# Routed experts of a two-branch layer in two passes, and a new layout of the steps beside the attention

## The chip, the cores and the metric

The kernel runs on one core of one Trainium2 chip. The metric is device time in microseconds, the median of several executions. Engines are called TensorE (PE, with its weight load PEld), VectorE (DVE), ScalarE (ACT), GpSimd (POOL) and SyncE (SP, which here only issues DMAs).

## The reference, cut to what matters

The input x is 8 batches of 512 tokens by 128 features. After a layer norm (xn) two branches are added to x. The first is a linear attention: 16 heads of width 8, rotary embedding, elu + 1, a decayed running state, an output projection and an RMS norm. The second is softmax attention with 16 query and 4 key/value heads of width 64, followed by routed experts:

```python
xn = _layernorm(x)
# branch 1: _L0_attn_ref(xn): S = b*S + k v^T along the tokens, y = q S / q z, projection, norm
# branch 2:
h = xn + attention(rmsnorm(xn, g1), wq, wk, wv, wo)      # causal, 16 heads
xf = rmsnorm(h, g2)
vals, idx = top_k(xf @ router_w + router_b, 2)           # 8 experts
scores = softmax(vals)
pos = cumsum(cumsum(one_hot(idx), axis=0), axis=1)       # counts over ALL tokens in order
emask = one_hot(idx) * (pos < 512)                       # capacity
m = max over the two of the expert ids that fit          # one expert per token
y = (gelu((xf @ w2[m]) * (xf @ w1[m]))) @ w3[m]          # w1, w2: 128x256, w3: 256x128
ffn = h + sum over k of (y where it fits, else xf) * scores[k]
out = x + branch1 + ffn
```

The counts run over all 4,096 tokens, so the routing of a batch needs the counts of the batches ahead of it.

## The kernel before, in words

**Bodies.** One attention batch after the other is worked off. A body is the program of one batch: 16 heads, and for each head eight places at which side steps may stand. `body_steps` writes this order by hand: `put(n, at, (kind, rel, i))` places step `kind` of batch b + rel at place `at` of head n, and all five engines walk the same list and emit their own part of each step. `run_bodies` calls it with -1 (a prologue, in which only steps of the first batch stand), 0 to 7, and 8 (an epilogue with the leftovers of the last batch). `Order` counts the semaphores from the list.

**The attention.** For a head, M makes the scores of a query tile (three matmuls, L764 to L766) into one of three banks, VectorE takes their negated maximum (L1164), ScalarE the exponential with its sum (X, L1007), TensorE transposes (S, L779) and ScalarE copies them out (L1019), V multiplies with the values for a pair of heads (L792), VectorE scales with the reciprocal (L1177), WO projects (L802). M of a head is issued two heads ahead of its S. Q and K project queries and keys (L723 to L725); VectorE multiplies with cosine and sine (L1339, L1340); SyncE swaps halves by four DMAs (L569); GpSimd adds (QR and KR, L651); ScalarE rounds (QH and KH, L1053); GpSimd takes the remainder (QL and KL, L643); SyncE then copies rows to qs (four DMAs, L576 to L579) or kh and klo (eight DMAs, L588, L589). Pair i of Q serves heads 2i and 2i + 1, and M of the first of them waits for the rows.

**The linear attention.** LV makes the values, SyncE stores them to v_rows (L561), and LW, issued by ScalarE's queue (L1044), reads them back copied over partitions into lin_area (2,048 KB). LK, LS and LO (GpSimd, VectorE, GpSimd) build and read the state; LP, LA, EE, LE, LB, LR, Z* are its other steps, CN and LY* its end.

**The routing.** For batch b - 1 in body b: H1 adds the attention to xn (L1317), H1S sums squares, GpSimd takes the root (L704), H1R scales with it and with g2 on VectorE into row_out (L1327, in body 1 to 8 after the scatter of the batch before), XF transposes (L880), LG makes the logits and the first choice (L885, L1346), G2 the second, G3 the running counts (L1364 to L1369, VectorE), PC the positions, P2 and P3 the chosen expert and its counts, RA, RK, RB, R2 the shares, the slots and the rows (L1426, L1431), SC scatters the 512 rows to DRAM by four indirect DMAs of GpSimd (L661), into regions by expert.

**Empty rows.** A tile that an expert doesn't fill must hold rows that change nothing. In body 0 step D, which stands in every head, stores 15 pieces of six tiles (L654).

**The experts.** After the last body, VectorE works out from the counts which expert each of 40 tiles of 128 rows belongs to (L1440 to L1461), SyncE loads a tile after a read of its place into a register (L606 ff.), and ten rounds of four tiles run as a pipeline: transpose (L924), one 128x512 product (L932), ScalarE's copy (L1085), VectorE's product (L1468), GELU (L1091), transpose (L942), copy (L1475), second product (L954), sum with the row (L1481), and an indirect store by GpSimd (L713). w_down is loaded at the start of body 8 by SyncE and the first product waits for both weights:

```python
            pe.wait_ge(s_act_end, 1)
            pe.wait_ge(s_expert, 1)
            pe.wait_ge(s_wexp, 32)
```

## Time and profile before

| what | before |
|---|---|
| median of 3 runs | 1099.11 us (1095.81 to 1101.91) |
| the profiled execution's own time | 1097.44 us |
| its span in the profile | 1095.6 us |
| mean granted TensorE clock, of full speed | 0.933 |
| busy: PE, DVE, ACT, POOL | 893.5, 837.8, 620.9, 583.8 us |
| instructions: PE, DVE, ACT, POOL | 6130, 1978, 1759, 566 |

A busy time is the union of an engine's instructions. The ends of matmuls are modelled, so a PE that is busy isn't PE at its peak. A row of the timeline gives in brackets how long the engine had been idle and what released it.

### The profile page before, as it was taken

To read this page: it belongs to the slowest core of one execution; us is meant where nothing else is said; L and a number is where in the kernel's file an instruction comes from. 1 tells how busy PE (TensorE), PEld (TensorE's weight loads), DVE (VectorE), ACT (ScalarE), POOL (GpSimd) and SP (SyncE) were. 2 spreads that over 40 slices of the span, in tenths; PEclk is the share of its full clock that TensorE was granted. 3 is DMA by queue.
4 is the path that set the end of the run, shared out by engine and by line. 5 is a ranking of instruction groups with operands and counts; after the bars stand their busy time and mean duration, and the time that the engine had idled before them with its cause. 6 is when DMAs were issued, how large, how long until landed. Compare 5 with 4: busy or idle time off the path is not lost.

```text
span 1095.6 us, 19747 instructions
## 1 busy us (share of the span) xinstructions
PE 893.5 (82%) x6130; PEld 666.3 (61%) x6130; DVE 837.8 (76%) x1978; ACT 620.9 (57%) x1759; POOL 583.8 (53%) x566
## 2 busy tenths in 40 slices
PE   2459879799889988899889998999899698942993
PEld 1347647666666666676667676667666576631662
DVE  3248857999789878998899789978898679743562
ACT  1237646576566656675668556756666556601550
POOL 1337664476536744575467547645675447421255
PEclk9579899999989999999989999999899899965997
DMA  4486655624373246424733473347334642222420
GB/s 151 114 233 194 184 173 136 153 49 98 102 162 75 71 108 161 96 69 102 179 77 88 96 182 79 84 100 166 92 76 99 154 101 59 86 69 73 109 83 28
DMA packets 67127, 123.58 MB, mean 113 GB/s; under 512 B 14210, under 2 KB 24708, under 8 KB 65744
## 3 DMA queue, kind: packets, MB, share of 16 engines
q1 hardware_dynamic: 59936, 87.32, 32.1%
q10 hardware_dynamic: 1152, 16.78, 7.0%
q0 software_dynamic: 5936, 18.22, 4.8%
q8 instruction: 51, 0.84, 0.3%
q14 instruction: 52, 0.43, 0.1%
HBM read 30.65 MB, written 20.83 MB: 47 GB/s over the span
## 4 chain that ended last, share of the span: by engine, by line
PE 35%; DVE 18%; SPq 13%; DMA 12%; issue 10%; POOL 8%; ACT 3%; POOLq 0%; DVEq 0%; ACTq 0%
DMA r_swap<-r_sin 6%; SPq L569 5%; PE bank L792 5%; PE bank L779 5%; PE bank L764 3%; PE bank L932 3%; DVE negm L1164 3%; PE bank L765 3%; PE bank L802 2%; POOL rot L651 2%; SPq L588 2%; PE bank L723 2%; DMA klo<-row_l 2%; DVE row_out L1327 2%; SPq L589 2%
## 5 line engine op out<-in xcount | busy, mean ns | idle before, releaser
L1007 ACT ACTIVATE p_area<-bank,negm 128x128 f32<-128x128 f32 (+3 forms) x512 | 270.5, 529 | 176.4 <-DVE negm L1164 174.1
L764 PE MATMUL bank<-kh,qs 128*128 128x128 f32 (+3 forms) x512 | 206.5, 403 | 98.7 <-ACT p_area L1007 41.4
L1164 DVE TENSOR_REDUCE negm<-bank 128x1 f32<-128x128 f32 (+3 forms) x512 | 237.3, 477 | 53.8 <-PE bank L766 51.8
L1019 ACT ACTIVATE pt<-bank 128x384 f32<-128x384 f32 (+1 forms) x384 | 201.9, 526 | 95.2 <-PE bank L779 93.8
L779 PE MATMUL bank<-c_all,p_area 128*128 128x128 f32 x1280 | 211.9, 282 | 2.0 <-ACT pt L1019 2.0
L764 PEld LDWEIGHTS bank<-kh,qs 128*128 128x128 f32 x512 | 101.1, 197 | 135.3 <-ACT p_area L1007 72.5
L651 POOL TENSOR_TENSOR rot<-rot,r_swap 128x512 f32<-128x512 f32 x80 | 106.4, 1330 | 140.9 <-DMA r_swap<-r_sin 139.3
L765 PE MATMUL bank<-klo,qs 128*128 128x128 f32 (+3 forms) x512 | 169.7, 331 | 0.0
L669 POOL COPY rden_q<-rden 128x256 f32<-128x256 f32 x128 | 59.0, 461 | 194.9 <-DVE rden L1169 193.1
L792 PE MATMUL bank<-pt,v 128*64 128x512 f32 (+3 forms) x1024 | 152.0, 439 | 1.3 <-ACT v L989 1.3
L779 PEld LDWEIGHTS bank<-c_all,p_area 128*128 128x128 f32 x1280 | 145.5, 146 | 9.8 <-ACT pt L1019 3.3
L766 PE MATMUL bank<-cb 128*128 128x128 bf16 x512 | 120.7, 236 | 0.0
L643 POOL TENSOR_TENSOR row_l<-rot,row_h 128x512 fp32r<-128x512 f32 x80 | 113.2, 1419 | 13.8 <-ACT row_h L1053 13.8
L792 PEld LDWEIGHTS bank<-pt,v 128*64 128x64 f32 x1024 | 69.1, 137 | 73.6 <-issue 56.9
L1007 ACT ACTIVATION_READ_ACCUMULATOR p_area<-bank,negm 128x1 f32 x512 | 104.6, 204 | 0.0
L765 PEld LDWEIGHTS bank<-klo,qs 128*128 128x128 f32 x512 | 102.1, 199 | 2.3
L1187 DVE TENSOR_TENSOR_SCAN lin_area<-beta_w,lin_area 128x512 f32<-128x512 f32 x64 | 102.6, 1604 | 0.0
L697 POOL TENSOR_TENSOR lin_area<-lin_area,qk_l 128x512 f32<-128x512 f32 x64 | 90.8, 1423 | 0.0
L766 PEld LDWEIGHTS bank<-cb 128*128 128x128 bf16 x512 | 50.6, 99 | 63.7 <-issue 57.6
L1053 ACT ACTIVATE row_h<-rot 128x512 fp32r<-128x512 f32 x80 | 50.2, 628 | 62.5 <-POOL rot L651 62.4
L692 POOL TENSOR_TENSOR lin_area<-lin_area,qk_l 128x512 f32<-128x512 f32 x64 | 84.8, 1335 | 0.0
L1339 DVE TENSOR_TENSOR rot<-bank,c_all 128x512 f32<-128x512 f32 x80 | 54.5, 682 | 30.1 <-POOL row_l L643 20.8
(212 smaller groups left out, 1633.4 us busy)
## 6 DMA issues: line engine op xcount, KB each, us to landing
r_swap<-r_sin SPq DMA_DIRECT2D x320, 64.0 KB, 2.0
qs<-row_h SPq DMA_DIRECT2D x128, 128.0 KB, 2.3
qs<-row_l SPq DMA_DIRECT2D x128, 128.0 KB, 2.4
lin_area<-v_rows ACTq DMA_DIRECT2D x8, 2048.0 KB, 13.5
sorted_rows<-empty_row POOLq DMA_DIRECT2D x15, 774.0 KB, 5.7
kh<-row_h SPq DMA_DIRECT2D x64, 128.0 KB, 2.4
klo<-row_l SPq DMA_DIRECT2D x64, 128.0 KB, 2.4
p_area<-sorted_rows SPq DMA_DIRECT2D x29, 129.0 KB, 2.1
```

The lines of the kernel that those rows point to most:

```text
L643: nc.gpsimd.tensor_tensor(row_l[:, r, :], rot[:, r, :], row_h[:, r, :], ALU.subtract).then_inc(s_low, 1)
L651: nc.gpsimd.tensor_tensor(rot[:, r, :], rot[:, r, :], r_swap[:, r, :], ALU.add).then_inc(s_rot, 1)
L697: nc.gpsimd.tensor_tensor(mine, mine, ql, ALU.mult).then_inc(s_seen, 1)
L764: nc.tensor.matmul(bk[:, 0:w], tile(qs[:, n % NQ, :], qt), kh[:, n // G, 0:w], start=True, stop=False)
L765: nc.tensor.matmul(bk[:, 0:w], tile(qs[:, n % NQ, :], qt), klo[:, n // G, 0:w], start=False, stop=False)
L766: nc.tensor.matmul(bk[:, w - P:w], ident_b, mask_qk_b, start=False, stop=True).then_inc(s_sc, 1)
L779: last = nc.tensor.transpose(bk[:, o:o + P], prob[:, n % NH, QOFF[qt] + j * P:QOFF[qt] + (j + 1) * P], const("ident"))
L792: last = nc.tensor.matmul(bk[a * HD:(a + 1) * HD, j * P:], v1[:, j * HKV + h, :], pt[:, (2 * i + a) % NH, POFF[j]:POFF[j] + T - P * j], st ...
L1007: nc.scalar.activation(prob[:, n % NH, QOFF[qt]:QOFF[qt] + w], score_bank[scored(b, rel, n, qt)][:, 0:w], ACT.Exp, bias=negm[:, n % NH, qt ...
L1019: nc.scalar.activation(pt[:, n % NH, POFF[js[0]]:POFF[js[0]] + w], turn_bank[(n * 3 + piece) % 2][:, 0:w], ACT.Copy).then_inc(s_p, 1)
L1164: v.tensor_reduce(negm[:, n % NH, qt:qt + 1], score_bank[scored(b, rel, n, qt)][:, 0:(qt + 1) * P], AX.X, ALU.max, negate=True).then_inc(s ...
L1187: v.tensor_tensor_scan(mine, beta_w[:, :], seen[:, i, :] if kind == "LS" else kl, 0.0, ALU.mult, ALU.add).then_inc(s_scan, 1)
```

## The change

1. **Two passes.** The 39 tiles (40 before) go in two passes. When body 7 has routed batch 6, only full tiles are named: 20 of them, five rounds (EARLY). Their rounds stand between the routing steps of batch 7 in body 8: round 0 at HG, 1 at PC, 2 at RA, 3 and 4 and the emptying of the pipeline at SC. The other 19 tiles are named at the end of the routing and run after it. Products now turn through three banks instead of four, the transposes use one bank, and w_down has its own semaphore, which only the first output waits for. ScalarE issues its load. SyncE reads the four places of a round into registers ahead of its four loads.
2. **Empty rows** are stored in 45 pieces, 44 of two tiles and one of one, one in each head of bodies 0, 1 and (13) 2, and each scatter of these bodies waits for its body's pieces.
3. **Routing spread over engines.** The scaling with the root goes to ScalarE (H1R), that with g2 to GpSimd (HG, one 128x512 operation), the running counts of G3 (six operations) and P3 (five) to GpSimd; P2 is shorter by three operations.
4. **The layout.** Nearly all `put` lines have other places. LW moves from head 1 to head 2, QL of pair 2 and of pair 3 in front of it.

The core of the diff:

```diff
-NS = -(-(B * NT + E - 1) // SG) * SG
-NG = NS // SG
+NS = B * NT + E - 1
+NG = -(-NS // SG)
+EARLY = 5
+NE = EARLY * SG
-NFILL, FILL = 15, 6
+FILLS = [(r + a, 2) for a in range(0, MOST, 2) for r in REGION]
+FILLS = FILLS[:2 * HQ] + [(REGION[0] + a, 2) for a in range(MOST, B * NT, 2)] + [(SPARE, 1)]
...
-    put(0, 4, ("LV", 0, 0), ("QL", 0, 2), ("BX", 0, 0), ("LN", 1, 0))
-    put(1, 1, ("LW", 0, 0))
-    put(1, 5, ("QL", 0, 3))
+    put(0, 5, ("QL", 0, 3))
+    put(1, 2, ("LV", 0, 0), ("QH", 0, 4))
+    put(2, 0, ("LW", 0, 0))
+    put(14, 7, ("QL", 1, 2), ("LY", 0, 0))
...
+        def rounds(which, kind):
+            if which != B:
+                return ()
+            return {"H1S": (-1,), "HG": (0,), "PC": (1,), "RA": (2,), "SC": (3, 4, 5, 6)}.get(kind, ())
...
+            sp.wait_ge(s_expert, 1)
+            for i in range(EARLY):
+                at_ = fetch(i)
+                if i == 0:
+                    sp.wait_ge(s_scat, 16 * (B - 1) * NT)
+                if i < NH:
+                    sp.wait_ge(s_tr, 3 * (HQ * B - NH + 1 + i))
+                else:
+                    sp.wait_ge(s_wo, HQ // 2 * B)
+                load(i, at_)
+            sp.wait_ge(s_expert, 2)
+            for i in range(EARLY, NG):
+                at_ = fetch(i)
+                if i == EARLY:
+                    sp.wait_ge(s_scat, 16 * B * NT)
+                load(i, at_)
...
-                    if kind == "D" and which == 0 and 1 <= i <= NFILL:
+                    if kind == "D" and (b + rel) * HQ + i < len(FILLS):
...
+                    if kind == "G3":
+                        pool.wait_ge(s_top, at("top", "G2", rel, 0))
+                        nc.gpsimd.tensor_tensor(tk[:, 0, :, 0], mx[:, 1, :], mx[:, 0, :], ALU.subtract).then_inc(s_dif, 1)
+                        nc.gpsimd.tensor_copy(ohc[:, 0], carry[:, :, :])
...
+                    if kind == "HG":
+                        pool.wait_ge(s_scaled, at("scaled", "H1R", rel, 0))
+                        nc.gpsimd.tensor_tensor(xf, xf, row("g2").unsqueeze(1).to_broadcast([P, NT, D]), ALU.mult).then_inc(s_xf, 1)
...
+            def expert_round(i, first, end):
+                for pair in range(2):
+                    if first <= i < end:
+                        for k in range(2 * pair, min(2 * pair + 2, size(i))):
+                            factor(i, k)
+                    if first < i <= end:
+                        turn_hidden(i - 1, pair)
+                if i + 1 < end:
+                    turn_tokens(i + 1)
+                if first <= i - 2 < end:
+                    outputs(i - 2)
...
+                        if early < 0:
+                            act.wait_ge(s_wo, HQ // 2 * B - 1)
+                            act.dma_start(wdown[:, :, :, :], w_down.rearrange("e (c p) n -> p e c n", p=P)).then_inc(s_wdown, 16)
+                            tokens(0)
...
+                    elif kind == "H1R":
+                        for n in range(NT):
+                            last = nc.scalar.activation(xf[:, n, :], h1[:, n, :], ACT.Copy, scale=st[:, 7, n:n + 1])
```

**SyncE at the start of body 0.** qs are the query rows that scores read, v_rows the store that LW reads back. Before:

```order
L569 DMA r_swap<-r_sin 32x512 x4
L561 DMA v_rows<-r_m 128x512
L576 DMA qs<-row_h 64x512
L577 DMA qs<-row_l 64x512
L578 DMA qs<-row_l 64x512
L579 DMA qs<-row_h 64x512
L569 DMA r_swap<-r_sin 32x512 x4
L576 DMA qs<-row_h 64x512
L577 DMA qs<-row_l 64x512
L578 DMA qs<-row_l 64x512
L579 DMA qs<-row_h 64x512
```

and with the change:

```order
L581 DMA r_swap<-r_sin 32x512 x4
L588 DMA qs<-row_h 64x512
L589 DMA qs<-row_l 64x512
L590 DMA qs<-row_l 64x512
L591 DMA qs<-row_h 64x512
L573 DMA v_rows<-r_m 128x512
L581 DMA r_swap<-r_sin 32x512 x4
L588 DMA qs<-row_h 64x512
L589 DMA qs<-row_l 64x512
L590 DMA qs<-row_l 64x512
L591 DMA qs<-row_h 64x512
```

Before, the store of v_rows stands ahead of the row copies of pairs 2 and 3; now both pairs are ahead of it, and what follows is K of the second key group and pair 4.

**TensorE at the end of the last batch's attention.** L802, now L932, is WO; L880, now L1010, is XF; L811 is the experts' first product. Before:

```order
L802 MATMUL bank<-wout,oT 128x128 x4
L880 MATMUL bank<-c_all,row_out 128x128 x4
L885 MATMUL bank<-wrt,atT 128x8 x4
L891 MATMUL bank<-oh,c_all 128x64
L893 MATMUL bank<-ohc,c_all 128x64
L899 MATMUL bank<-pick,c_all 128x32
L901 MATMUL bank<-pickc,c_all 128x32
L908 MATMUL bank<-pcarry,c_all 128x8
```

and with the change:

```order
L811 ISA
L811 MATMUL bank<-lin_area,xn 128x512
L796 MATMUL bank<-c_all,p_area 128x128 x4
L1010 MATMUL bank<-c_all,row_out 128x128 x4
L1015 MATMUL bank<-wrt,atT 128x8 x4
L807 TENSOR_LOAD expert
L807 ISA x2
```

The first two rows are the last of four products of round 0. The transpose and the logits of the routing now stand behind these four and behind the transposes of round 1.

**VectorE at the same place.** L1317, now L1475, is H1; L1214 is the experts' product. Before:

```order
L1317 TENSOR_TENSOR h<-xres,bank 128x512 [waits s_wo,s_la]
L1142 SCALAR_TENSOR_TENSOR sq,st<-h 128x128 [waits s_chain]
L1142 SCALAR_TENSOR_TENSOR sq,st<-h 128x128 x3
L1145 TENSOR_SCALAR st<-st 128x4 [waits s_chain]
L1327 SCALAR_TENSOR_TENSOR row_out<-h,st,rows_sb 128x128 [waits s_rstd,s_scat,s_var]
L1327 SCALAR_TENSOR_TENSOR row_out<-h,st,rows_sb 128x128 x3
L1346 TENSOR_TENSOR lg<-bank,rows_sb 128x32 [waits s_fill,s_xf]
```

and with the change:

```order
L1475 TENSOR_TENSOR h<-xres,bank 128x512 [waits s_wo,s_la]
L1297 SCALAR_TENSOR_TENSOR sq,st<-h 128x128 [waits s_chain]
L1297 SCALAR_TENSOR_TENSOR sq,st<-h 128x128 x3
L1300 TENSOR_SCALAR st<-st 128x4 [waits s_chain]
L1214 TENSOR_TENSOR r_m<-bank,r_a 128x256 [waits s_ehc,s_var]
L1214 TENSOR_TENSOR r_m<-bank,r_a 128x256 [waits s_ehc] x3
L1497 TENSOR_TENSOR lg<-bank,rows_sb 128x32 [waits s_dif,s_fill,s_var]
```

The scaling by the root has gone from VectorE, and the logits (L1346, now L1497) stand behind four products of round 0.

## Rows read from the trace of the kernel before

**Rows 1.** The page, part 1: busy time, share of the span, instructions

```profile
PE 893.5 (82%) x6130; PEld 666.3 (61%) x6130; DVE 837.8 (76%) x1978; ACT 620.9 (57%) x1759; POOL 583.8 (53%) x566
```

**Rows 2.** Windows: us, busy PE, PEld, DVE, ACT, POOL, clock, DMA share, GB/s

```profile
60.00:77.00 17.00, 4.20 (x24) 3.00 (x23) 6.13 (x14) 4.27 (x14) 3.80 (x5) 0.74 1.01 288
77.00:179.00 102.00, 89.15 (x612) 67.46 (x611) 69.25 (x134) 61.24 (x177) 64.52 (x64) 0.91 0.58 171
545.00:657.00 112.00, 101.67 (x722) 76.73 (x721) 98.65 (x234) 72.92 (x208) 65.67 (x64) 0.97 0.46 110
856.00:965.00 109.00, 93.22 (x676) 68.70 (x673) 82.76 (x196) 64.93 (x187) 55.05 (x54) 0.95 0.38 99
968.00:1006.00 38.00, 5.99 (x25) 5.33 (x26) 16.47 (x80) 0.80 (x2) 5.91 (x6) 0.52 0.21 64
1022.00:1073.00 51.00, 51.00 (x283) 35.72 (x282) 31.00 (x76) 27.09 (x71) 27.33 (x28) 1.00 0.31 86
```

**Rows 3.** Timeline: start, duration, engine; broadcasts, the row copies, the scores behind them

```profile
59.10 0.60 ACTq L1044 DMA_DIRECT2D lin_area<-v_rows  x1
...
61.63 0.97 SPq L579 DMA_DIRECT2D qs<-row_h  x1
...
76.69 0.44 PE L764 MATMUL bank<-kh,qs 128*128 128x128 f32 x1 [12.80 <-issue]
...
863.71 0.52 ACTq L1044 DMA_DIRECT2D lin_area<-v_rows  x1
...
877.24 0.45 PE L764 MATMUL bank<-kh,qs 128*128 128x128 f32 x1 [9.04 <-issue]
```

**Rows 4.** The page, part 6: DMA issues, KB each, median us to landing

```profile
lin_area<-v_rows ACTq DMA_DIRECT2D x8, 2048.0 KB, 13.5
sorted_rows<-empty_row POOLq DMA_DIRECT2D x15, 774.0 KB, 5.7
```

**Rows 5.** Timeline, VectorE: two successive routing scalings, so one body

```profile
546.77 3.39 DVE L1327 SCALAR_TENSOR_TENSOR row_out<-h,st,rows_sb 128x128 f32<-128x128 f32 x4
...
659.24 3.31 DVE L1327 SCALAR_TENSOR_TENSOR row_out<-h,st,rows_sb 128x128 f32<-128x128 f32 x4
```

**Rows 6.** Waits of TensorE, 545 to 657 us: total, times, longest

```profile
PE bank L764 <- ACT p_area L1007: 3.6, 4, 1.6
PE bank L880 <- DVE r_sin L1340: 2.4, 1, 2.4
```

**Rows 7.** Groups on VectorE, whole run: busy us, mean ns, idle before

```profile
L1327 DVE SCALAR_TENSOR_TENSOR row_out<-h,st,rows_sb 128x128 f32<-128x128 f32 x32 | 21.6, 733 | 5.0 <-DMA sorted_rows<-row_out,slot 5.0
...
L1367 DVE TENSOR_TENSOR ohc<-ohc,oh 128x16 f32<-128x16 f32 x16 | 17.1, 1070 | 0.5
...
L1368 DVE TENSOR_TENSOR carry<-ohc,oh 128x16 f32<-128x16 f32 x8 | 8.6, 1069 | 0.3
```

**Rows 8.** Timeline, VectorE: the last batch's routing

```profile
967.38 0.69 DVE L1317 TENSOR_TENSOR h<-xres,bank 128x512 f32<-128x512 f32 x1 [1.32 <-PE bank L802]
...
974.32 1.14 DVE L1327 SCALAR_TENSOR_TENSOR row_out<-h,st,rows_sb 128x128 f32<-128x128 f32 x4 [4.99 <-DMA sorted_rows<-row_out,slot]
...
982.46 0.38 DVE L1367 TENSOR_TENSOR ohc<-ohc,oh 128x16 f32<-128x16 f32 x2
...
990.91 0.69 DVE L1431 TENSOR_TENSOR row_out<-yl,row_out 128x512 f32<-128x512 f32 x1
```

**Rows 9.** Small and mid operations on GpSimd: ns minimum, median, maximum; first, last start

```profile
L704 POOL TENSOR_TENSOR st<-st,half x32: 1006/1017/1270, 5.5 to 969.5; 128x4 f32<-128x4 f32 x32
...
L669 POOL COPY rden_q<-rden x128: 386/397/1328, 49.4 to 956.5; 128x256 f32<-128x256 f32 x128
```

**Rows 10.** Timeline: the experts' start, their last sum, the last store

```profile
1005.46 1.12 PE L924 MATMUL bank<-c_all,p_area 128*128 128x128 f32 x4 [16.62 <-DMA p_area<-sorted_rows]
...
1079.93 1.13 DVE L1481 SCALAR_TENSOR_TENSOR p_area<-bank,p_area 128x128 f32<-128x128 f32 x4 [2.23 <-PE bank L954]
...
1088.47 0.98 POOL L713 DMA_INDIRECT out<-p_area  x1 [0.30 <-issue]
```

More of the change, by code:

```diff
@@ new lines, in turn_hidden @@
+            def turn_hidden(i, pair):
+                if i * 2 + pair > 0:
+                    pe.wait_ge(s_ehtc, i * 2 + pair)
+                for k in range(2 * pair, min(2 * pair + 2, size(i))):
+                    pe.wait_ge(s_ehg, i * SG + k + 1)
+                    for c in range(2):
+                        last = nc.tensor.transpose(bank[4][:, (k % 2) * HID + c * P:(k % 2) * HID + (c + 1) * P],
+                                                   ehg[i % 2][:, k, c * P:(c + 1) * P], const("ident"))
+                last.then_inc(s_eht, 1)
@@ L733, in body @@
                 for kind, rel, i in order.steps[which]:
+                    for early in rounds(which, kind):
+                        if early < 0:
+                            turn_tokens(0)
+                        else:
+                            expert_round(early, 0, EARLY)
                     if (kind, rel, i) in ring:
@@ L1159, in body @@
                     kind, rel, i = step
+                    for early in rounds(which, kind):
+                        if early >= 0:
+                            expert_round(early, 0, EARLY)
                     bk = side_bank[ring[step][0]] if step in ring else None
```

554 lines of the change are left out of this document (285 added, 269 removed), and 4 rows, old and new, of the table COUNTED.

## The prediction

> **What bounds the kernel now.** I read the page's shares first, then the windows of single stages, then what ends the idle time inside them. Over the whole run TensorE is busy for 82%, VectorE for 76% and GpSimd for 53% [rows 1]; no engine is full, so the question is what each stage waits for.
>
> The windows show four kinds of stage [rows 2]. Inside a steady body (545 to 657 us, one of six that look alike) TensorE is busy for 101.67 of 112 us and VectorE for 98.65: both near full, and one body takes 112.5 us from one routing scaling to the next (659.24 - 546.77) [rows 5]. TensorE's largest wait there is for the exponentials, 3.6 us, and the second is a transpose of the routing, 2.4 us [rows 6]. In the first body there is a hole: from 60 to 77 us TensorE is busy for 4.20 of 17 us while the DMA share is 1.01 at 288 GB/s. Then the last body, 109 us. Then a routing tail: from 968 to 1006 us TensorE is busy for 5.99 of 38 us, at a granted clock of 0.52, which is mostly the lower level of 1.2 GHz; it had had almost nothing to do before. Last, the experts: from 1022 to 1073 us TensorE is busy without a gap, at full clock.
>
> **The change part by part.** The sum is made against the profiled execution, 1097.44 us (span 1095.6), which lies 1.67 us under the median of the runs, 1099.11.
>
> *a. The hole in the first body.* The broadcast LW is issued at 59.10 us, and row copies of query pair 2 are still being issued at 61.63; the next head's scores wait until 76.69, after 12.80 us of idle [rows 3]. One broadcast moves 2,048 KB in 13.5 us, and a piece of empty rows is 774 KB [rows 4], so the two together fill all DMA engines. In the new order the copies of pairs 2 and 3 are ahead of the store that LW reads, and LW itself stands most of a head later. The rows behind it (K of the second group, pair 4) serve heads 8 and up, whose scores are six heads away, some 40 us at a sixteenth of 112 us per head. So the 12.8 us go. The rest of that body (77 to 179) has 89.15 us busy of 102, 87%, against 91% in the steady body, worth 3.4 us; the empty rows there shrink from 11.6 to 4.1 MB, and I give 1.5 of these. **-14 us** (bounds 0 and -17).
>
> *b. The same hole in the last body.* There LW is issued at 863.71 and scores start at 877.24 after 9.04 us of idle [rows 3]. **-9 us** (0 to -9).
>
> *c. The load of VectorE.* The scaling of H1R took 21.6 us in the run, the chained counts of G3 17.1 and 8.6 [rows 7]: 47.3 us, 5.9 per batch. Some ten smaller operations go too (the rest of G3, the copies and sums of P3, three of P2); the nearest rows are 0.19 us (0.38 for two) in the tail, where GpSimd rests [rows 8], and 1.07 us in the mean [rows 7], so between 1.9 and 10.7 us; I take 3.4, near the lower end, because most of them aren't behind a chain there. Together VectorE loses about 9.3 us of 98.65. What that is worth in time: the last body is the nearest row. There VectorE has 82.76 us and TensorE 93.22; less its hole it takes 100 us, 12.5 less than a steady body, with 8.5 less on TensorE and 15.9 less on VectorE. So beyond what TensorE lost, 4 us came for 15.9 of VectorE, or a quarter; 9.3 gives 2.3. I add 2.2 for the transpose that no longer waits (2.4 us in rows 6; the new layout puts XF two heads behind the scaling). -4.5 us per body, for six steady bodies -27, and -3 in the last. ScalarE gets four scalings of the kind that its idle share of 35% (72.92 busy of 112) hides, GpSimd one 128x512 product and eleven small operations. Their price there no row shows; the ends are 0.4 us (a 128x256 copy) and 1.02 us (a root of four elements) [rows 9]; with 0.4 it is 4.4 us and with 1.02 us 11.2 us on an engine that is busy for 65.67 of 112, so they lie beside other work, if in front of nothing urgent. **-30 us** (0 to -9 per body, so 0 to -60).
>
> *d. Empty rows in bodies 1 and 2.* 7.3 MB move there now: 29 pieces of 258 KB. A piece is a third of one that took 5.7 us to land [rows 4], in a body whose DMA share is 0.46 [rows 2]. Each issue is one more GpSimd operation ahead of the copy of the reciprocals in each head. **+3 us** (0 to +8).
>
> *e. Naming the early tiles in body 7.* Some twenty small VectorE operations between the routing of batch 6 and the last value products: 20 times about 0.2 us (the tail's 0.19, rows 8) is 4 us, partly where VectorE has nothing else. **+2 us** (0 to +5).
>
> *f. The tail.* Times from H1 of the last batch, at 967.38. Before, R2 begins at +23.5 (990.91), the first transpose of the experts at +38.1 (1005.46), the last sum ends at +113.7 (1079.93 + 1.13), the last store is issued at +121, and the span ends at +128 [rows 8, 10]. Ten rounds and the filling of the pipeline took 75.6 us, near 6.6 per round and 9 for the ends. With the change round 0 can start when its tiles are there. They wait for the scatter of batch 6, which also held the scaling back until 974.32, for 4.99 us [rows 8]; with a load behind it, +10. XF stands behind round 0 on TensorE, and VectorE's logits behind its products. So rounds 0, 1 and 2 lie in series with the routing: 3 x 6.6 = 19.8 us, of which I let 3 be hidden by waits of the old chain. R2 then comes at +40. Naming takes about 5 us of VectorE, in which products stand still; rounds 3 and 4 and the emptying 13.2 + 5, to +63. Scatter and loads of the late tiles (14.5 us before, from 990.91 to 1005.46) are covered by that. Five rounds with new ends, 33 - 1 + 9 = 41, end at +104 instead of +113.7, and the stores follow as before. **-8 us**, with a bit off for half clock in early rounds (bounds: all idle of 32 us filled, -32; nothing hidden and the early rounds at the lower clock, +15).
>
> Sum: -14 - 9 - 30 + 3 + 2 - 8 = -56, so 1041.4 in this execution's scale, and **1043 us** against the median of the runs.
>
> **A rule against part c.** The small counts show the port: two of them took 0.38 us in the tail [rows 8], but one takes 1.07 us in the mean in the bodies, where GpSimd works [rows 7]. The Trainium skill, Perfetto Trace Analysis, section Optimizing Scalar/DVE Operations, says that VectorE and GpSimd share a read port and that offloading between the two might not help. By that the sum would lack part c's gain from VectorE; the row agrees that there is contention, and it doesn't say whether moving the operation ends it.
>
> **The rivals.**
> - *Relief of VectorE is worth nothing* (0.18). The moved work comes back as longer waits of the remaining VectorE operations on GpSimd. For it: 1.07 against 0.19 us. Against it: ScalarE takes the largest part, and the operation that VectorE waited in is itself gone. Time: 1043 + 27 = 1070.
> - *The tail gains nothing or loses* (0.15). Rounds stand in the path of the routing and run at the lower clock, as TensorE had after its rest (0.52 in rows 2). Part f is then +10: 1061.
> - *The holes move and don't close* (0.07). LW now meets the copies of K and swaps that are later late. Parts a and b give 3 of 23: 1063.
> - *More than that* (0.14). VectorE is the true pacemaker, a body falls by 9 us instead of 4.5 (-27 more), and the tail hides two thirds of its idle (-12 more): about 1004.
> - *Slower than before* (0.06): GpSimd becomes the bound. With 1.02 us for each small operation [rows 9], GpSimd gets 12.6 us in every body and 14 more in bodies 1 and 2, and since its steps run in order, query rows behind them come late to the scores. This decides from the point where a body grows by 4 us instead of shrinking by 4.5. With +7 per body over seven, +49, and the rest unchanged (-14 - 9 + 3 + 2 - 8): about 1122. Against it: 65.67 + 12.6 is still under 80 of 112.
> - That the change doesn't do what it says I leave out: the orders show it.
>
> **How the numbers follow.** My forecast gets 0.40, with its own range of 1025 to 1058. The likeliest is 1043. Downwards the range reaches to 1008, which leaves half of the fourth rival out; upwards it takes in the first three, to 1078. About 0.17 is left outside. A measurement of this kernel can tell about 0.5%, 5.5 us. All cases but the fifth are faster by more than that; I leave 0.04 for a mixture that cancels: faster 0.90, same 0.04, slower 0.06.
>
> **What would show it.** Right: no idle of TensorE over 5 us for a new head's scores near 60 and 860 us; a steady body of 107 to 109 us, VectorE busy for about 90 us in it; the empty rows in three bodies without new waits for row copies; TensorE over half busy in the 38 us that follow H1; the span's end 115 to 125 us after the last H1 instead of 128. Wrong: a steady body of 112 us or more, the negated maxima waiting behind GpSimd, the GpSimd operations of G3 near 1 us each, or the early rounds ending later than 70 us behind H1.

## The result, and the profile after

| | before | changed |
|---|---|---|
| median | 1100.51 us (1095.81 to 1107.09, 4 runs) | 1029.54 us (1028.55 to 1031.70, 4 runs) |
| ratio, 95% interval | | 0.9354 (0.9302 to 0.9406) |
| profiled execution, span | 1097.44, 1095.6 us | 1028.55, 1026.7 us |
| mean granted clock | 0.933 | 0.952 |

The changed kernel is faster by 6.5%. Between the two profiled executions 68.9 us are gone, 13 more than the 56 that were forecast. Page of the changed kernel, part 1 (before: [rows 1]):

```profile
PE 880.3 (86%) x6123; PEld 656.1 (64%) x6123; DVE 818.3 (80%) x1861; ACT 627.7 (61%) x1792; POOL 646.9 (63%) x691
```

VectorE lost 117 instructions but only 19.5 us of its 837.8; GpSimd gained 63.1 us. Windows of the changed kernel (columns as in [rows 2]): the old hole in the first body, a steady body, the last body, and three stretches of the tail:

```profile
60.00:77.00 17.00, 15.18 (x92) 11.16 (x89) 12.84 (x32) 12.28 (x35) 10.25 (x11) 0.90 0.73 184
582.00:689.00 107.00, 99.67 (x726) 75.59 (x725) 95.30 (x217) 73.78 (x213) 73.50 (x76) 0.97 0.48 115
797.00:897.00 100.00, 90.24 (x648) 67.45 (x647) 79.44 (x195) 65.12 (x188) 55.74 (x63) 0.95 0.38 99
902.00:940.00 38.00, 23.31 (x94) 14.04 (x94) 13.48 (x48) 16.17 (x37) 4.34 (x13) 0.78 0.32 93
940.00:964.00 24.00, 16.10 (x72) 10.86 (x72) 16.64 (x59) 6.32 (x17) 12.30 (x13) 0.86 0.33 96
964.00:1012.00 48.00, 37.55 (x207) 25.86 (x207) 22.05 (x57) 16.06 (x43) 24.13 (x25) 1.00 0.19 56
```

From 60 to 77 us TensorE is busy for 15.18 us instead of 4.20. A steady body keeps TensorE's work and VectorE falls from 98.65 to 95.30 us. In the tail TensorE is busy for 23.31 of the first 38 us instead of 5.99, at a granted clock of 0.78 instead of 0.52; and still the tail is hardly shorter, as the rows on VectorE show (last H1, last R2, last sums):

```profile
902.04 0.69 DVE L1475 TENSOR_TENSOR h<-xres,bank 128x512 f32<-128x512 f32 x1 [1.32 <-PE bank L932]
...
944.31 0.69 DVE L1571 TENSOR_TENSOR row_out<-yl,row_out 128x512 f32<-128x512 f32 x1
...
1011.50 0.87 DVE L1227 SCALAR_TENSOR_TENSOR p_area<-bank,p_area 128x128 f32<-128x128 f32 x3 [1.78 <-PE bank L835]
```

R2 starts 42.3 us behind H1 (before 23.5), and the last sum ends 110.3 behind it (before 113.7).

**Where the time went.** The start of LYR (once per body, on VectorE) marks the bodies in the timeline. The table is worked out from these rows; "first body" runs from the first negated maximum to the first LYR, "steady" is the mean of bodies 4 to 6, and the tail is counted from the last H1 to the end of the last sum. The last two columns hold R2 and that end. The labels e1 to e11 are the experiments below.

| kernel | first body | bodies 1, 2, 3 | steady | last body | R2 | last sum | median us |
|---|---|---|---|---|---|---|---|
| before | 136.4 | 113.0, 115.5, 112.6 | 111.8 | 108.7 | +23.5 | +113.7 | 1100.5 |
| changed | 112.1 | 106.7, 109.8, 100.9 | 107.2 | 100.7 | +42.3 | +110.3 | 1029.5 |
| e1 order alone | 125.2 | 112.6, 112.6, 108.4 | 110.5 | 97.9 | +19.9 | +110.9 | 1064.6 |
| e2 scaling, counts back | 113.0 | 110.0, 113.1, 106.0 | 111.0 | 101.6 | +45.1 | +111.9 | 1053.9 |
| e3 one pipeline | 113.3 | 110.1, 112.4, 101.0 | 107.7 | 99.9 | +42.0 | +105.4 | 1029.8 |
| e4 rounds behind routing | 112.5 | 107.8, 112.1, 101.2 | 107.7 | 99.8 | +27.0 | +109.1 | 1029.6 |
| e5 spread pieces alone | 124.8 | 118.4, 126.2, 115.0 | 112.9 | 110.8 | +23.3 | +113.8 | 1110.3 |
| e6 old pieces | 129.3 | 106.9, 106.6, 101.7 | 105.7 | 98.9 | +43.4 | +111.4 | 1038.6 |
| e7 counts back | 113.4 | 109.9, 110.5, 105.2 | 110.7 | 100.2 | +42.7 | +109.6 | 1050.0 |
| e8 improved | 113.4 | 106.8, 109.1, 101.7 | 107.8 | 99.5 | +27.5 | +96.0 | 1017.5 |
| e9 e8, pieces later | 109.7 | 109.8, 108.9, 108.4 | 107.4 | 99.7 | +27.7 | +95.8 | 1019.9 |
| e10 load on VectorE | 112.8 | 109.3, 112.3, 104.3 | 110.8 | 101.5 | +43.9 | +111.9 | 1049.6 |
| e11 broadcast earlier | 115.5 | 111.9, 112.5, 106.7 | 107.0 | 99.1 | +41.8 | +110.0 | 1042.2 |

Kernels with the same attention bodies (changed, e3, e4, e8) differ by up to 3.4 us in a single body, so a difference of one body counts from about 3 us, one of the steady mean from about 1.

**A smaller hole behind the broadcast.** Body 3 takes 100.9 us and bodies 4 to 6, with the same instructions, 107.2. In bodies 4 to 7 TensorE stands idle once for 4.8, 4.9, 4.5 and 4.2 us, some 14 to 15 us behind the issue of LW; in body 3 no idle is longer than 1 us. The chain in body 4 of the changed kernel, where LW is issued at 487.05 us:

```profile
499.48 1.26 POOL L685 TENSOR_TENSOR rot<-rot,r_swap 128x512 f32<-128x512 f32 x1 [6.81 <-DMA r_swap<-r_sin]
...
500.77 0.63 ACT L1161 ACTIVATE row_h<-rot 128x512 fp32r<-128x512 f32 x1 [6.19 <-POOL rot L685]
501.31 0.67 ACT L1113 ACTIVATE p_area<-bank,negm 128x512 f32<-128x512 f32 x1
...
502.12 0.69 PE L894 MATMUL bank<-kh,qs 128*128 128x384 f32 x1 [4.79 <-ACT p_area L1113]
```

and the same addition on GpSimd in body 3, where LW is issued at 386.59 us:

```profile
391.70 1.70 POOL L685 TENSOR_TENSOR rot<-rot,r_swap 128x512 f32<-128x512 f32 x1
```

The addition is KR of the second key group, and it needs four small swaps of 64 KB that SyncE issues next to LW. In body 3 the last of them is issued 0.14 us ahead of LW and lands after 2.0 us; in body 4 it is issued 0.44 us behind LW and lands after 11.8 us. ScalarE's rounding KH waits for the addition, and the exponential that TensorE needs stands behind KH in ScalarE's queue. In bodies 0 to 3 the last swap is ahead of LW by 0.14 to 0.91 us and lands after 2.0 to 3.5; in bodies 4 to 7 it is behind by 0.06 to 0.44 us and lands after 11.0 to 11.9. The steady bodies before have no idle of TensorE over 2.4 us. Body 2 varies by this wait: e3 and e4 have it there (5.8 and 6.1 us, in e4 although the swap was issued 0.32 us ahead of LW) and take 112.4 and 112.1 us, the changed kernel and e8 don't and take 109.8 and 109.1. No run moves these swaps or KH alone, so what the wait costs is read from body 3 against its neighbours: about 6 us per body.

### The profile page after: what moved, and what is told of

Read it like the earlier page. It is cut to its first block and busy times, and to the rows that moved or that the text cites. A ratio compares the mean times of both kernels' runs of the same rounds, so it can differ in the third digit from the quotient of the medians.

```text
span 1026.7 us, 19789 instructions
## 1 busy us (share of the span) xinstructions
PE 880.3 (86%) x6123; PEld 656.1 (64%) x6123; DVE 818.3 (80%) x1861; ACT 627.7 (61%) x1792; POOL 646.9 (63%) x691
## 5 line engine op out<-in xcount | busy, mean ns | idle before, releaser
L894 PE MATMUL bank<-kh,qs 128*128 128x128 f32 (+3 forms) x512 | 203.7, 398 | 59.0 <-ACT p_area L1113 39.8
L1125 ACT ACTIVATE pt<-bank 128x384 f32<-128x384 f32 (+1 forms) x384 | 203.1, 529 | 38.8 <-PE bank L909 37.5
L909 PE MATMUL bank<-c_all,p_area 128*128 128x128 f32 x1280 | 209.7, 280 | 0.2
L685 POOL TENSOR_TENSOR rot<-rot,r_swap 128x512 f32<-128x512 f32 x80 | 106.8, 1335 | 140.6 <-DMA r_swap<-r_sin 128.5
L894 PEld LDWEIGHTS bank<-kh,qs 128*128 128x128 f32 x512 | 100.2, 196 | 88.6 <-ACT p_area L1113 54.6
L677 POOL TENSOR_TENSOR row_l<-rot,row_h 128x512 fp32r<-128x512 f32 x80 | 109.8, 1373 | 15.1 <-ACT row_h L1161 14.1
L1345 DVE TENSOR_TENSOR_SCAN lin_area<-beta_w,lin_area 128x512 f32<-128x512 f32 x64 | 113.4, 1773 | 0.0
L1113 ACT ACTIVATION_READ_ACCUMULATOR p_area<-bank,negm 128x1 f32 x512 | 106.7, 208 | 0.0
L728 POOL TENSOR_TENSOR lin_area<-lin_area,qk_l 128x512 f32<-128x512 f32 x64 | 99.5, 1564 | 0.0
L733 POOL TENSOR_TENSOR lin_area<-lin_area,qk_l 128x512 f32<-128x512 f32 x64 | 88.9, 1396 | 0.0
L932 PE MATMUL bank<-wout,oT 128*128 128x128 f32 x512 | 70.1, 281 | 0.9 <-DVE oT L1335 0.9
```

Of the source, the lines that this page charges most:

```text
L677: nc.gpsimd.tensor_tensor(row_l[:, r, :], rot[:, r, :], row_h[:, r, :], ALU.subtract).then_inc(s_low, 1)
L685: nc.gpsimd.tensor_tensor(rot[:, r, :], rot[:, r, :], r_swap[:, r, :], ALU.add).then_inc(s_rot, 1)
L728: nc.gpsimd.tensor_tensor(seen[:, i, :], seen[:, i, :], kl, ALU.mult).then_inc(s_kv, 1)
L894: nc.tensor.matmul(bk[:, 0:w], tile(qs[:, n % NQ, :], qt), kh[:, n // G, 0:w], start=True, stop=False)
L909: last = nc.tensor.transpose(bk[:, o:o + P], prob[:, n % NH, QOFF[qt] + j * P:QOFF[qt] + (j + 1) * P], const("ident"))
L1113: nc.scalar.activation(prob[:, n % NH, QOFF[qt]:QOFF[qt] + w], score_bank[scored(b, rel, n, qt)][:, 0:w], ACT.Exp, bias=negm[:, n % NH, qt ...
```

## The experiments

### The order alone (e1), the relief of VectorE (e2, e7, e10)

**e1.** The kernel before with all `put` lines of the change except HG's; nothing else of the change but the one wait of XH that the new order needs.

```diff
-    put(1, 1, ("LW", 0, 0))
+    put(2, 0, ("LW", 0, 0))
...
+                        if b + rel > 0:
+                            act.wait_ge(s_fill, at("fill", "Q", rel - 1, HQ // 2 - 1))
```

> The kernel before with the new order of the steps alone: no second pass, the empty rows as before in 15 pieces in body 0, the scaling and the running counts on VectorE as before. Theory 1, the prediction's (the order closes the holes and saves the 2.2 us of XF's transpose, the rest of a steady body comes from VectorE's relief): 1100 - 14 - 9 - 7 x 2.2 = about 1062, a steady body at 110. Theory 2, the order is nearly all of it: the bodies fall as in the changed kernel (first body -24, six steady ones -6 each, last -8), 1100 - 67 = about 1033, and a steady body is at 107. Theory 3, the order alone only moves the holes: 1090 or more.

Measured: 1064.56 us, ratio 0.9696 (0.9646 to 0.9745); steady body 110.5. This is theory 1's number, but its parts are other ones: the first body gives 11.2 us, a steady body 1.3, the last body 10.8. In the first body a new hole stands in the place of the old. ScalarE's timeline of e1 (its last exponential ahead of the hole, LW, the next exponential):

```profile
65.66 0.58 ACT L1003 ACTIVATE p_area<-bank,negm 128x384 f32<-128x384 f32 x1 [0.43 <-DVE negm L1162]
...
72.94 0.60 ACTq L1042 DMA_DIRECT2D lin_area<-v_rows  x1
73.58 0.69 ACT L1003 ACTIVATE p_area<-bank,negm 128x512 f32<-128x512 f32 x1 [7.25 <-DMA v_rows<-r_m]
```

SyncE issues the store of v_rows at 66.23 us, behind pieces of 774 KB at 64.69 and 67.19; LW, which ScalarE issues and which waits for that store, follows at 72.94, and the exponential behind LW in ScalarE's queue has waited 7.25 us by then; TensorE idles for 7.38 us. In the steady bodies of e1 TensorE has the smaller wait behind LW too, for 3.3 to 3.5 us. In the changed kernel, with the small pieces, the same wait is short: the store is issued at 65.38, LW at 69.02, and the exponential behind it lost 0.52 us:

```profile
69.02 0.63 ACTq L1152 DMA_DIRECT2D lin_area<-v_rows  x1
69.69 0.69 ACT L1113 ACTIVATE p_area<-bank,negm 128x512 f32<-128x512 f32 x1 [0.52 <-DVE negm L1322]
```

**e2 and e7.** The changed kernel with the scaling and the counts back on VectorE (e2), and with the counts alone (e7).

```diff
-                        link(nc.gpsimd.tensor_tensor(ohc[:, 1], carry[:, :, :], oh[:, 0], ALU.add))
+                        link(v.tensor_tensor(ohc[:, 1], carry[:, :, :], oh[:, 0], ALU.add))
...
-                            last = nc.scalar.activation(xf[:, n, :], h1[:, n, :], ACT.Copy, scale=st[:, 7, n:n + 1])
+                            last = v.scalar_tensor_tensor(xf[:, n, :], h1[:, n, :], st[:, 7, n:n + 1], row("g2"),
+                                                          ALU.mult, ALU.mult)
```

The first pair stands for all operations of G3 and P3 that had moved; the second is in e2 alone.

> The changed kernel with the scaling (four fused operations at the place of HG) and the running counts of G3 and P3 back on VectorE. Theory 1 (VectorE's relief is worth a quarter of its load): VectorE gets some 8 us back per body, a steady body grows by 2 us, about 1045. Theory 2 (the order is nearly all): a steady body grows by under 0.7 us, 1029.5 + 5 = about 1034. Theory 3 (VectorE is the pacemaker): a steady body grows by 6 us or more, 1070 and over. In the tail the scaling now stands behind the products of round 0 on VectorE, which adds up to 3 us whatever the theory.

> The changed kernel with the running counts of G3 and P3 alone back on VectorE; the scaling stays on ScalarE and GpSimd. e2 with both back had steady bodies of 111.0 against 107.2. If VectorE's load sets the price, the counts (some 5 us of the 8 per body, since each costs 1 us there) give over half of that: +2 to +2.5 per steady body, about 1044. If the scaling is what counts (it stands in front of the routing, and TensorE waits for its transpose), the counts give under 1 per body: 1030 to 1036.

Measured: e2 1053.90 us (ratio 0.9609, 0.9533 to 0.9685), e7 1049.99 (0.9560, 0.9511 to 0.9609). Both back cost 24 us, the counts alone 20; the two intervals overlap, so what the scaling adds is not resolved. A steady body grows by 3.8 and 3.5 us. Theory 1 of e2 wanted 2, theory 3 six or more, and e7's expectation gave the counts at most 2.5: all three missed. VectorE's busy time in the whole run is 850.5 in e2 and 842.5 us in e7, against 818.3; in bodies 4 to 6 it is 4.9 and 4.0 us more per body, so a body pays for eight to nine tenths of it. The window of a steady body of e7 (110 us; to be held beside 95.30 of 107 above):

```profile
596.00:706.00 110.00, 100.75 (x721) 75.63 (x718) 98.69 (x226) 73.11 (x212) 69.84 (x64) 0.97 0.46 110
```

**e10.** The changed kernel with seven more instructions on VectorE in each body, which compute something that is not used.

```diff
+                    if kind in ("G3", "P3"):
+                        for n in range(4 if kind == "G3" else 3):
+                            v.tensor_reduce(extra[:, n:n + 1], const("cos_s"), AX.X, ALU.max)
```

> The changed kernel with seven maxima over 128x512 of a constant added on VectorE in each body, four at the place of G3 and three at that of P3, into a buffer nobody reads: about 0.68 us each by the negated maxima, 4.7 us per body, in no chain and with one input. In e7 VectorE had 4.4 us more per body and the body took 3.5 more. Theory 1 (VectorE's time sets the body's, whatever the work): 0.8 of 4.7, +3.8 per steady body, about 1057. Theory 2 (the chains of small operations and their waits are what cost, not the time): under 1.5 per steady body, 1030 to 1040. In the tail the seven add up to 4.7 us whatever the theory.

Measured: 1049.56 us, ratio 0.9511 (0.9448 to 0.9574). The group took 34.4 us in the run, 4.3 per body, and a steady body grew by 3.6 us:

```profile
L1519 DVE TENSOR_REDUCE extra<-c_all 128x1 f32<-128x512 f32 x56 | 34.4, 674 | 0.1
```

Work with no chain, no second input and no use costs 0.84 of its time. So theory 1 for the bodies: of what VectorE is given, a steady body pays eight to nine tenths, whether it is small and chained or not. The tail, which was to take 4.7 us more whatever the theory, took 1.6 (last sum at +111.9), and the time stayed 7 us under theory 1's 1057.

### The empty rows (e5, e6, e9)

**e5** puts the pieces of the change alone into the kernel before, **e6** the old 15 pieces into the changed kernel.

```diff
-NFILL, FILL = 15, 6
+FILLS = [(r + a, 2) for a in range(0, MOST, 2) for r in REGION]
+FILLS = FILLS[:2 * HQ] + [(REGION[0] + a, 2) for a in range(MOST, B * NT, 2)] + [(SPARE, 1)]
```

```diff
-FILLS = [(r + a, 2) for a in range(0, MOST, 2) for r in REGION]
-FILLS = FILLS[:2 * HQ] + [(REGION[0] + a, 2) for a in range(MOST, B * NT, 2)] + [(SPARE, 1)]
+FILLS = [(6 * q, 6) for q in range(15)]
```

> The kernel before with the empty rows alone spread over three bodies. In e1 (order alone) the first body took 125.2 us from the first maximum to LYR, before 136.4, in the changed kernel 112.1: 13 us of the first body are thus not the order's. Theory 1, that they are the empty rows': here the first body falls by 10 to 14 us (to 122 to 126), and bodies 1 and 2 grow by 0 to 2 each: about 1087. Theory 2, the prediction's (the pieces are worth 1.5 us, 3 us are given back): 1097 to 1100.

> The changed kernel with the empty rows in 15 pieces of six tiles in body 0. Theory 1: the first body grows by 11 to 13 us to about 124, bodies 1 and 2 fall by 0 to 3 each: about 1040. Theory 2: the first body grows by 1.5 us, bodies 1 and 2 fall by 3 together: 1028.

Measured: e5 1110.33 us, ratio 1.0113 (1.0078 to 1.0147), so 1.1% slower than the kernel before; e6 1038.62, ratio 0.9460 (0.9424 to 0.9495). Theory 1 has the first body right in e5, -11.6 us, and too small in e6, +17.2 instead of 11 to 13. In e6 ScalarE's wait of e1 is back: the store is issued at 68.05 us, LW at 74.77, and TensorE idles for 7.4 us behind it. That is less than half of the 17.2; the rest lies in waits of 1 to 3 us later in the body, which no run takes apart. For the bodies behind it e5 missed: they grow by 5.4 and 10.7 us instead of 0 to 2. In the old order LW is issued at 294.87 us in the third body and two pieces at 294.69 and 298.12, and the row copies of the next head are issued until 303.5. TensorE's timeline of e5 behind them, and the window:

```profile
309.92 0.45 PE L767 MATMUL bank<-kh,qs 128*128 128x128 f32 x1 [10.80 <-issue]
```

```profile
300.00:310.00 10.00, 0.08 (x1) 0.11 (x1) 1.58 (x4) 0.22 (x2) 0.00 (x0) 0.67 0.98 248
```

That is the hole of [rows 3] again, with a DMA share of 0.98. In the new order bodies 1 and 2 together are 3.0 us longer in the changed kernel than in e6, but 2.4, 6.4 and 9.0 us longer in e8, e4 and e3, whose bodies are the same. The difference holds two things. e6 has the smaller wait behind LW in these bodies (4.0 and 4.8 us) and the changed kernel hasn't: its store of v_rows, beside the pieces, takes 4.0 and 3.8 us to land there, against 2.3 in bodies 4 to 7, so LW comes later and the swaps are ahead of it. Held beside body 3, which has neither pieces nor wait (100.9 us), the pieces cost 5.8 and 8.9 us. Order and pieces are worth more together than alone: the pieces alone cost 12.8 us; on top of the rest of the change they give 9.1 by the medians of two sets of runs (1038.62 against 1029.54) and 1.1% by the ratios.

**e9.** e8 (below) with each piece one body later, none in body 0.

```diff
-                    if kind == "D" and (b + rel) * HQ + i < len(FILLS):
+                    if kind == "D" and 0 <= (b + rel - 1) * HQ + i < len(FILLS):
```

> e8 with the pieces of empty rows one body later: none in body 0, 32 tiles each in bodies 1 and 2, the rest in body 3, each still ahead of the scatter that needs them. Theory 1 (pieces in the first body cost in proportion: 11.6 MB there gave 129.3 us in e6, 4.1 MB 112.1): the first body falls by up to 9 us more, body 3 (101.7, now without pieces) grows by 1 to 2, 1010 to 1014. Theory 2 (with 4.1 MB nothing waits for them any more, since ScalarE's wait for the store of v_rows was all of it): first body 112 to 113 as in e8, and the time 1016 to 1019.

Measured: 1019.85 us, ratio 0.9235 (0.9176 to 0.9295), which can't be told from e8. Neither theory fits: the first body falls by 3.7 us instead of 9 or none, and body 3 takes 108.4 instead of 101.7, a growth of 6.7 us instead of 1 to 2. The windows of that body, changed kernel without pieces and e9 with 13:

```profile
374.00:475.00 101.00, 98.20 (x723) 73.52 (x722) 95.40 (x216) 73.86 (x213) 73.34 (x76) 1.00 0.51 122
```

```profile
374.00:482.00 108.00, 99.59 (x720) 74.12 (x719) 99.53 (x215) 73.05 (x212) 79.92 (x89) 0.98 0.55 143
```

TensorE has no wait behind LW in this body in either kernel, so the 6.7 us are the price of 13 pieces. The instructions of VectorE are the same, but it is busy for 4.1 us more, and GpSimd, which issues the pieces, for 6.6. That the pieces cost through these two engines fits what a steady body pays for VectorE's load (e10); it was not tried by itself.

### The place of LW (e11)

```diff
-    put(0, 4, ("LP", 0, 1))
+    put(0, 4, ("LP", 0, 1), ("LV", 0, 0))
-    put(1, 2, ("LV", 0, 0), ("QH", 0, 4))
+    put(1, 2, ("LW", 0, 0), ("QH", 0, 4))
-    put(2, 0, ("LW", 0, 0))
```

> The changed kernel with LV four places and LW six places earlier (LV at head 0, place 4, LW at head 1, place 2), so that the broadcast stands ahead of the row copies of pair 4 and of the keys and next to those of pair 3. Theory 1 (the place of LW against the row copies closes the hole): a wait of TensorE of 5 us or more comes back in the first 40 us of each body, worst in the first and the last, and each grows by 3 to 9 us: 1050 or more. Theory 2 (the copies of pairs 2 and 3 are ahead and the pieces are small, so LW's place is free): within 5 us of the changed kernel.

Measured: 1042.21 us, ratio 0.9432 (0.9369 to 0.9495). Neither theory in full: bodies 0 to 3 grow by 3.4, 5.2, 2.7 and 5.8 us, the steady bodies and the last not at all. The swaps say why. With LW early all four swaps of the second key group are issued behind it in every body, the last by 4.1 to 5.2 us, and that one lands after 10.1 to 11.4 us. TensorE then waits for an exponential in every body: 5.0, 4.9, 4.8 and 4.6 us in bodies 0 to 3, where the changed kernel has no such wait, and 3.8, 3.9, 5.2 and 4.0 in bodies 4 to 7, where it has 4.8, 4.9, 4.5 and 4.2. So LW's place against these swaps decides over some 5 us of a body, and the changed kernel wins them in four bodies of eight. The old hole of 9 us in the last body doesn't come back with LW early. It is not LW's place that closed it; the row copies ahead of it are the part of the order that e11 leaves alone, and no run tries them alone.

### The tail (e3, e4, e8)

**e3** runs the two passes as one pipeline.

```diff
-            return {"H1S": (-1,), "HG": (0,), "PC": (1,), "RA": (2,), "SC": (3, 4, 5, 6)}.get(kind, ())
+            return {"H1S": (-1,), "HG": (0,), "PC": (1,), "RA": (2,), "SC": (3, 4)}.get(kind, ())
...
-            turn_tokens(EARLY)
             for i in range(EARLY, NG + 2):
-                expert_round(i, EARLY, NG)
+                expert_round(i, 0, NG)
```

**e4** is e3 with all rounds behind the routing:

```diff
+            return {"H1S": (-1,), "SC": (0, 1, 2, 3, 4)}.get(kind, ())
```

> The changed kernel with the two passes run as one pipeline: round 5 follows round 4 with no emptying and refilling, everything else as it is. Theory A: the tail gained little since the pipeline is emptied and filled again; the tokens of round 5 are turned 969.8 us into the span behind the emptying although their tiles were there before; with one pipeline they come about 961, so 8 us less: about 1021. Theory B: what holds round 5 is the naming, the scatter and the loads of the late tiles, and then only 0 to 3 us go: 1027 to 1029.5.

> As e3 (one pipeline), but all rounds stand behind the routing of the last batch; only the turning of the first tokens stays in front, and the early tiles are still named in body 7 and loaded during the routing. Theory A (rounds between the routing steps delay the routing by as much as they bring forward): R2 comes 24 us behind the last H1 instead of 42, naming ends at +29, ten rounds of 6.8 us and 9 us of ends follow: last sum at +106, some 4 us worse than e3 by its theory A, about 1025. Theory B (the interleaved rounds were hidden in the routing's waits): three rounds come back in full, 20 us over e3, 1041 or more.

Measured: e3 1029.83 us (ratio 0.9357, 0.9299 to 0.9414), e4 1029.60 (0.9364, 0.9316 to 0.9412). By the medians nothing moved; within the traces, counted from the last H1, the last sum ends at +105.4 in e3 and +109.1 in e4, against +110.3. One pipeline saves 4.9 us of the 8 that theory A gave it. In these executions the last H1 comes 8.0 us (e3) and 4.8 us (e4) later than in the changed kernel, partly by the wait behind LW in body 2, so the gain is seen in the tail alone and the medians don't confirm it. e4 speaks for its theory A: with no round between the routing steps R2 comes 15 us sooner, and the end is only 3.7 us later than in e3. The first rounds cost the routing most of what they bring forward. Three rows of the changed kernel show how. ScalarE comes to the routing's scaling at 911.45 us, since the copy of the tokens, which waits for their load, stands ahead of it:

```profile
910.96 0.60 ACT L1055 ACTIVATE xn<-bank 128x512 f32<-128x512 f32 x1 [13.32 <-PE bank L796]
911.45 1.26 ACT L1177 ACTIVATE row_out<-h,st 128x128 f32<-128x128 f32 x4
```

On TensorE, eight parts of products take 5.96 us at the start of the tail, at a granted clock of 0.62, and 3.69 at full clock, so a round that is brought forward there costs more; and the naming of the late tiles holds VectorE between R2 and the products of round 3:

```profile
912.83 5.96 PE L811 MATMUL bank<-lin_area,xn 128*128 x8 [1.92 <-issue]
...
949.99 2.07 PE L811 MATMUL bank<-lin_area,xg 128*128 x2 [6.02 <-DVE r_m L1214]
...
971.81 3.69 PE L811 MATMUL bank<-lin_area,xg 128*128 x8 [1.39 <-ACT xg L1055]
```

**e8.** A version that uses these readings, its edit shown against the changed kernel: the tokens of round 0 are turned and copied behind the routing's logits (G2), round 0 stands at G3 (on ScalarE at P2, behind the exponential), round 1 at P3, the others behind the routing, and the late tiles are named behind round 2.

```diff
-            return {"H1S": (-1,), "HG": (0,), "PC": (1,), "RA": (2,), "SC": (3, 4, 5, 6)}.get(kind, ())
+            first = {"P2": (0,)} if scalar else {"G3": (0,)}
+            return {"G2": (-1,), "P3": (1,), "SC": (2, 3, 4), **first}.get(kind, ())
...
+                        if early == 2:
+                            name_tiles(link, 1)
+                            own = (s_expert, 2)
```

> Meant to beat both: one pipeline as in e3, only two rounds between the routing steps (0 while GpSimd counts in G3, 1 in P3), tokens and transposes of round 0 behind the routing's scaling and logits on ScalarE and TensorE, round 0 of ScalarE behind the exponential, so that the table is loaded once, and the late tiles named behind round 2. From e3 and e4: TensorE has 76 us of work in the tail and idles for 29 us in e3, of which 6 behind the naming, 2 on the exponential's tables and some 4 by the lower clock could go. Last sum 98 us behind the last H1 instead of 105.4 in e3 and 110.3 in the changed kernel, so about 1018. If the tail is set by the loads of the late tiles or by the routing, it stays at 105 and the time at 1025 or more.

Measured: 1017.46 us (1013.39 to 1021.34), ratio 0.9266 (0.9222 to 0.9309), 12 us under the changed kernel by the medians; the two were timed in different sets of runs, and their intervals meet at 0.930, so the trace's 14 us in the tail are the firmer evidence. R2 starts at +27.5, the last sum ends at +96.0:

```profile
904.85 0.69 DVE L1478 TENSOR_TENSOR h<-xres,bank 128x512 f32<-128x512 f32 x1 [1.32 <-PE bank L933]
...
932.35 0.69 DVE L1574 TENSOR_TENSOR row_out<-yl,row_out 128x512 f32<-128x512 f32 x1
...
1000.00 0.87 DVE L1227 SCALAR_TENSOR_TENSOR p_area<-bank,p_area 128x128 f32<-128x128 f32 x3 [1.78 <-PE bank L836]
```

TensorE's work in the 96 us is 75.64 us, the same as in e4 (75.68 of 110) and e3 (76.60 of 106); what went is idle time. Which of its four edits gave how much was not tried one by one.

## Why the prediction was right and wrong

The time came out 13 us below the forecast, inside the narrower range of its likeliest case; the sum was right in sign in every term, but sizes were off both ways, and that they came out so near is in part luck. Of the 68.9 us, the first body less the longer prologue gave 21.7 (forecast 14), bodies 1 to 6 37.5 (27 less 3), the last body 8.0 (10) and the tail 3.4 (8); 1.9 were lost between the last LYR and the last H1.

- **a, first body, -14.** Measured -24.3 from the first maximum to the first LYR, less 2.6 us that the prologue got longer. The step that failed is the value of the empty rows, given as 1.5 us. By e1 the order closes 11.2; the other 13.1 come when the pieces are small (e6 gives 17.2 back when they are large again). The forecast took the broadcast and the row copies to be the whole hole; it didn't ask who waits for the store of v_rows, and so missed that ScalarE holds the exponentials behind LW, for 7.3 us in e1 and in e6. What the rest of the 13.1 is made of stays open.
- **b, last body, -9; e, naming, +2; c there, -3.** Together -10 forecast, -8.0 measured. The order alone gives -10.8 (e1). Against e1 the changed kernel takes 2.8 us more although its VectorE has less to do: the naming runs from 887.30 to 892.31 us on VectorE, and TensorE waits 3.42 us behind it. So e is 3 to 5 us rather than 2, at the upper bound. The hole of 9.0 us is gone, but the wait behind LW stands in this body too, for 4.2 us.
- **c, steady bodies, -4.5 each.** Measured -4.6 in bodies 4 to 6, by two errors that cancel. VectorE was to lose 9.3 us per body and to give a quarter of it back, 2.3, with 2.2 for XF's transpose. It lost 3.4 (98.65 to 95.30), because operations that stayed got longer, and that little was worth nearly its full time: 3.8 us for the scaling and the counts together (e2), 3.5 for the counts (e7), while the order gave 1.3 (e1). The wait for the transpose is gone, but the order brought the smaller wait behind LW. Here the step that failed is "the rows behind it (K of the second group, pair 4) serve heads 8 and up, whose scores are six heads away": those rows had the time, but ScalarE's rounding of K, which waits for the late swap, stands in front of exponentials that are needed at once. Body 3, where the swap is in time, fell by 11.7. The quarter came from comparing a steady with the last body, which differ in more than VectorE's load. The rival "more than that", VectorE as the true pacemaker, was right in its mechanism (0.84 of what is added, e10), though its -9 wasn't reached, since the load fell so little.
- **d, pieces in bodies 1 and 2, +3.** The changed kernel against e6 gives +3.0, which is right by luck: the pieces cost 5.8 and 8.9 us in the two bodies, and the wait behind LW that they happen to prevent gives part of it back. In the old order they cost 16 (e5).
- **f, the tail, -8.** Measured -3.4 to the last sum, and e1, with one pass and all on VectorE, has -2.8. So two passes gave 0.6 us of the 8. R2 came at +42.3, as the three rounds in series at +40 had said. The failed step is the one behind it: the emptying was put at +63 and the end of the five late rounds at +104, and the sum left out that the new pass starts with the emptying in front of it. Its first transposes run at 969.83 us, +67.8, though SyncE had begun to load its tiles at 952.63, and its first products come at +69.8. With the naming in body 7 the two passes gave nothing that shows; they paid once they were one pipeline with fewer rounds in front (e8).
- **The rivals.** That VectorE's relief is worth nothing is refuted by e2 and e7; its 1070 also took away the transpose's 2.2 us per body, which don't hang on VectorE's relief. That the holes move was set too dear, 20 us with both holes open, but its mechanism, LW beside the swaps of K, is what bodies 4 to 7 show, at 4.2 to 4.9 us each. The slow rival is refuted: the operations it priced at 1.02 us took 0.19 to 0.47 us in the mean on GpSimd, 2.8 us per body in all. That the tail gains nothing or loses was nearest for the tail, though with +10 it was set too dear. By the profile's tests the body (107.2) and the span's end (124.7 behind H1) came right, VectorE's 90 us did not.

**Why VectorE's load fell so little.** Group lines of the changed kernel, VectorE (two inputs; one input, same tile), then GpSimd:

```profile
L1505 DVE TENSOR_TENSOR eq<-eq,c_all 128x32 f32<-128x32 f32 x16 | 16.2, 1014 | 0.5
...
L1530 DVE TENSOR_TENSOR emi<-em,c_all 128x64 f32<-128x64 f32 x8 | 7.2, 894 | 0.3
L1533 DVE TENSOR_REDUCE tk<-emi 128x4 f32<-128x64 f32 x8 | 1.8, 220 | 0.3
```

```profile
L743 POOL TENSOR_TENSOR ohc<-ohc,oh 128x16 f32<-128x16 f32 x16 | 4.3, 270 | 1.3
L744 POOL TENSOR_TENSOR carry<-ohc,oh 128x16 f32<-128x16 f32 x8 | 3.7, 468 | 0.6
```

The counts that took 1.07 us on VectorE [rows 7] take 0.27 and 0.47 on GpSimd. But the product with the order of ids (L1505, before L1354) went from 572 to 1014 ns, 7.0 us of the run. The large scans went from 1604 to 1773 ns, 10.8 us of the run, of which 8.8 lie in bodies 1 and 2, where the pieces are; in bodies 4 to 6 they grew by 0.4 us per body, the product by 1.3. The small scan of r_a went the other way, by 3.7 in the run. L1533, a maximum over the 64 elements that L1530 wrote, has one input and takes 220 ns where L1530 takes 894. The Trainium skill, SBUF — State Buffer, section Who interferes with whom, says that a VectorE instruction with two SBUF inputs contends with a GpSimd instruction that reads SBUF and that tensor_reduce never does; the rows agree. The Trainium skill's rule that was weighed in the forecast (Perfetto Trace Analysis, Optimizing Scalar/DVE Operations), that moving work between these two engines might not help, is half borne out: VectorE's load fell by 3.4 us per body instead of 9.3, but putting the counts back cost 3.5 us per body (e7), so moving them did help.

## What to carry to other kernels

Price an engine's load by adding a known load to it (seven idle maxima here) instead of comparing stages that differ in several things. A wait in the queue of an engine that issues a DMA stops everything behind it on that engine: ask what is late behind a transfer's producer, too. A row that is needed only much later can still stop an engine now, if one of its steps stands in that engine's queue. Where small transfers are issued next to a very large one, look in every body at which is issued first, since half a microsecond decided over some 5 us of a body here. Work that is brought forward into a chain pays only for what the chain leaves idle, and a pipeline that is emptied and filled again gives much of it back.

## What the runs showed of the hardware

- A 64 KB swap that is issued 0.14 us or more ahead of the 2 MB broadcast lands after 2.0 to 3.5 us in the changed kernel, one that is issued 0.06 to 0.44 us behind it after 11.0 to 11.9.
- A small VectorE operation with two SBUF inputs (L1505) takes 0.19 us in the tail and mostly 1.2 us in the bodies, with the same shape, while the counts on GpSimd take 0.2 us in the median in both, with single ones up to 1.24 in the bodies.
- GpSimd's issue of a piece of empty rows takes about 0.75 us, and in the new order VectorE is busy for 4 to 6 us more with the same instructions in a body with 13 to 16 of them (99.53 against 95.40 us, e9, and 101.6 in the changed kernel's bodies 1 and 2). In the old order (e5) it was under 2 us more.
- The exponential between two GELUs of the early rounds costs ScalarE two table loads of 1.28 us (at 932.00 and 935.02 us in the changed kernel); with the exponential ahead of round 0 one is left (e8).
- Body 3 takes 101 us without pieces where bodies 4 to 6, with the same instructions, take 107. TensorE is busy for 98.20 instead of 99.92 us at a granted clock of 1.00 instead of 0.97, and its idle is 2.8 instead of 7.1 us, by the wait behind LW; together these are the 6 us.
